# Graph attention with a residual layer norm: the last ten graphs use one bank for attention and output and the other for projections, and the vector work of the final graphs is put in another order

## The edit

`home(t)` becomes bank 0 for all graphs but 127, which has bank 1. All projections of the last ten graphs go to bank 1. TensorE's list after graph 118 follows from that: `attend` waits for `y_read` of the graph ahead of it, `project_qk` and `project_v` wait for `v_done` and `qk_done` of the projection ahead of them. `scores(121)` is put ahead of `attend(119)`, `project_v(127)` a graph earlier, and both transposes of graph 127 ahead of `project_out(126)`. The work of all graphs up to the `project_out` of graph 118 is as it was.

On VectorE, `bias_first` (bias ahead of `keep_oT_lo`) now holds for graph 119 and graph 124, and the `normalise` of graph 118 comes after the bias and the `keep_oT_lo` of the next round. For graph 124 the round ends after `norm_steps`, which is a new name for residual, statistics, mean and variance, and eps. A new list `last_graphs` holds the rest. ScalarE takes the last three exponentials of graph 127 ahead of two copies of graph 126, and GpSimd has a list for the last folds and scalings.

The bank of a graph:

```diff
-TAIL_BANK = (1, 0, 0, 1)
...
 def home(t):
-    return 0 if t <= TAIL else TAIL_BANK[t % QUAD]
+    return 1 if t == BATCH - 1 else 0
```

On TensorE, in `last_graphs`, with t = `TAIL`:

```diff
-                pe.wait_ge(v_done, t + 4)
-                attend(t + 1)
                 pe.wait_ge(oT_lo_done, t + 1)
                 scores(t + 3)
+                wait_y_read(t)
+                attend(t + 1)
                 transpose_probs(t + 2, 0)
                 pe.wait_ge(xT_lo_done, CHUNKS * QUADS)
-                wait_y_read(t)
-                project_qk(LAST, 0, 0)
+                pe.wait_ge(v_done, t + 4)
+                project_qk(LAST, 0, 1)
                 project_out(t + 1)
                 transpose_probs(t + 2, 1)
...
+                for i in range(2, 5):
+                    wait_y_read(t + i - 1)
+                    attend(t + i)
+                    if i == 4:
+                        pe.wait_ge(qk_done, k + 3)
+                    scores(t + i + 2)
+                    transpose_probs(t + i + 1, 0)
+                    pe.wait_ge(qk_done, k + i - 1)
+                    project_v(t + i + 2, 1)
+                    project_out(t + i)
+                    transpose_probs(t + i + 1, 1)
+                    pe.wait_ge(v_done, t + i + 3)
+                    project_qk(LAST, i - 1, 1)
...
                 scores(t + 9)
+                wait_y_read(t + 6)
                 attend(t + 7)
                 transpose_probs(t + 8, 0)
-                wait_y_read(t + 6)
+                pe.wait_ge(v_done, t + 8)
                 project_v(t + 8, 1)
                 project_out(t + 7)
                 transpose_probs(t + 8, 1)
+                pe.wait_ge(v_done, t + 9)
+                project_v(t + 9, 1)
 
                 wait_y_read(t + 7)
                 attend(t + 8)
                 transpose_probs(t + 9, 0)
-                project_v(t + 9, 1)
+                transpose_probs(t + 9, 1)
                 project_out(t + 8)
-                transpose_probs(t + 9, 1)
 
                 attend(t + 9)
                 project_out(t + 9)
```

On ScalarE, in `graph(t)`, where the three exponentials stood behind the two copies before:

```diff
+                if t == BATCH - 3:
+                    exp_trio(t + 2, 3)
                 if more:
                     keep_pT(t + 1, 2)
                     keep_pT(t + 1, 3)
```

VectorE's new list, for t = 125:

```diff
+            def last_graphs():
+                t = BATCH - 3
+                mask_sum(t + 1, 1)
+                for trio in range(4):
+                    bias_trio(t + 2, trio)
+                for step in (mask_reciprocal, mask_live, mask_scale):
+                    step(t + 1, 1)
+                keep_oT_lo(t)
+                keep_v(t + 1, 1)
+                mask_half(t + 2, 0)
+                normalise(t - 1)
+                dve.wait_ge(probs_done, 2 * (t + 1) + 2)
+                mask_half(t + 2, 1)
+                dve.wait_ge(out_done, t)
+                norm_steps(t)
+                keep_v(t + 2, 1)
+                normalise(t)
+                keep_oT_lo(t + 1)
+                norm_steps(t + 1)
+                keep_oT_lo(t + 2)
+                normalise(t + 1)
+                dve.wait_ge(out_done, t + 2)
+                norm_steps(t + 2)
+                normalise(t + 2)
```

And GpSimd's:

```diff
+            def last_graphs():
+                t = BATCH - 3
+                fold_half(t + 2, 0)
+                pool.wait_ge(mask_steps, MASK_STEPS * (t + 1) + 4)
+                fold_half(t + 2, 1)
+                scale_half(t + 1, 1)
+                scale_half(t + 2, 0)
+                scale_half(t + 2, 1)
+                inverse_std(t)
+                add_bo(t + 1)
+                inverse_std(t + 1)
+                add_bo(t + 2)
+                inverse_std(t + 2)
```

More of the change, by code:

```diff
@@ L384, in last_graphs @@
                 project_out(t + 1)
                 transpose_probs(t + 2, 1)
-                wait_y_read(t + 1)
-                attend(t + 2)
-                scores(t + 4)
-                transpose_probs(t + 3, 0)
-                pe.wait_ge(qk_done, k + 1)
-                project_v(t + 4, 0)
-                project_out(t + 2)
-                transpose_probs(t + 3, 1)
-                pe.wait_ge(v_done, t + 5)
-                project_qk(LAST, 1, 0)
-                pe.wait_ge(qk_done, k + 2)
@@ L727, in graph @@
                     keep_oT_lo(g)
-                if more2:
-                    for trio in range(4):
-                        bias_trio(t + 2, trio)
+                for trio in range(4):
+                    bias_trio(t + 2, trio)
                 if bias_first:
                     keep_oT_lo(g)
+                if t == TAIL + 1:
+                    normalise(TAIL)
                 if b == 1 and has_after:
@@ L754, in graph @@
                 if b % 2 == 0 and t <= TAIL:
-                    keep_v(t + 3, turn)
-                if g >= 0:
-                    normalise(g)
-                if more2:
+                    keep_v(t + 3, 1)
+                if t < TAIL + 6:
+                    if g >= 0:
+                        normalise(g)
                     mask_half(t + 2, 1)
                 if t == TAIL:
-                    residual(t)
-                    statistics(t)
-                    mean_variance(t)
-                    add_eps(t)
-                    normalise(t)
+                    norm_steps(t)
+            def last_graphs():
+                t = BATCH - 3
+                mask_sum(t + 1, 1)
+                for trio in range(4):
+                    bias_trio(t + 2, trio)
+                for step in (mask_reciprocal, mask_live, mask_scale):
+                    step(t + 1, 1)
+                keep_oT_lo(t)
+                keep_v(t + 1, 1)
+                mask_half(t + 2, 0)
+                normalise(t - 1)
+                dve.wait_ge(probs_done, 2 * (t + 1) + 2)
+                mask_half(t + 2, 1)
+                dve.wait_ge(out_done, t)
+                norm_steps(t)
+                keep_v(t + 2, 1)
+                normalise(t)
[6 more added lines that the diff above has]
+                normalise(t + 2)
             dve.sem_inc(y_read, 1)
@@ L785, in _ @@
             mask_half(1, 1)
-            for t in range(BATCH):
+            for t in range(BATCH - 3):
                 graph(t)
+            last_graphs()
         @block.gpsimd
```

78 lines of the change are left out of this document (26 added, 52 removed).

## What the kernel has to compute

```python
q = (x @ Wq.T).reshape(B, N, 12, 32); k = (x @ Wk.T).reshape(...)
v = (x @ Wv.T + bv).reshape(...)
a = einsum('bnhd,bmhd->bhnm', q, k) * SCALE + adj[:, None]
a = where(all(a == 0, axis=-1)[..., None], -inf, a)
a = nan_to_num(softmax(a, axis=-1))
o = einsum('bhnm,bmhd->bnhd', a, v).reshape(B, N, 384) @ Wo.T + bo
out = layernorm(x + o)          # over the features, eps 1e-5, no gain
```

## The kernel as it stood

| | us |
|---|---|
| median of 3 runs | 1237.23 |
| lowest and highest of them | 1236.19, 1237.37 |
| the profiled execution | 1235.19 |
| its span, first to last instruction | 1233.4 |
| TensorE busy in the span | 1211.4 (98%) |
| VectorE, ScalarE, GpSimd busy | 1042.1 (84%), 1014.2 (82%), 866.9 (70%) |
| granted TensorE clock, mean | 0.996 of full speed |

### Profiler output for the unedited kernel

One profiled execution on the slowest core, in us unless ns is written; L12 is line 12 of the kernel. 1 busy time (PEld: TensorE's weight loads), 2 busy tenths in 40 slices (PEclk: granted clock), 3 DMA queues, 4 the chain that ended last, 5 costly groups with the idle time before them and its releaser, 6 DMA issues.

```text
span 1233.4 us, 34622 instructions
## 1 busy us (share of the span) xinstructions
PE 1211.4 (98%) x11796; PEld 1063.3 (86%) x11796; DVE 1042.1 (84%) x5094; ACT 1014.2 (82%) x4007; POOL 866.9 (70%) x775
## 2 busy tenths in 40 slices
PE   8999999999999999999999999999999999999896
PEld 7888888888888888888888888888888888888885
DVE  5688888888888888888888888888888888888886
ACT  5888888888888888888888888888888888888775
POOL 1676777777777777777777777777777777777774
PEclk9999999999999999999999999999999999999999
DMA  7022221221221221221222212212212212222100
GB/s 235 8 81 70 72 80 51 83 80 55 87 80 47 86 81 56 80 67 66 80 66 76 81 46 87 80 55 87 80 47 82 86 55 80 62 72 80 61 28 27
DMA packets 58897, 88.87 MB, mean 72 GB/s; under 512 B 3680, under 2 KB 54624, under 8 KB 58720
## 3 DMA queue, kind: packets, MB, share of 16 engines
q1 hardware_dynamic: 58720, 86.65, 21.0%
HBM read 61.47 MB, written 25.17 MB: 70 GB/s over the span
## 4 chain that ended last, share of the span: by engine, by line
PE 95%; DVE 2%; ACT 1%; issue 1%; DMA 0%; POOL 0%; POOLq 0%; SPq 0%; DVEq 0%
PE turn_bank L219 22%; PE turn_bank L221 21%; PE turn_bank L220 21%; PE pT_bank L267 15%; PE score_bank L255 9%; PE turn_bank L285 4%; PE score_bank L285 3%; DVE neg_a L653 1%; ACT probs L520 0%; DMA xT_raw<-xT_dram 0%; DVE out_sb L716 0%; ACT pT L527 0%; DVE xT_lo L628 0%; ACT qkT L512 0%; DVE stats L702 0%
## 5 line engine op out<-in xcount | busy, mean ns | idle before, releaser
L520 ACT ACTIVATE probs<-neg_a,neg_max 128x128 f32<-128x128 f32 x1536 | 596.8, 399 | 4.3 <-DVE neg_max L653 4.3
L811 POOL TENSOR_TENSOR probs<-probs,row_scale 128x768 f32<-128x768 f32 x256 | 376.5, 1471 | 210.9 <-DVE row_scale L681 210.9
L653 DVE CUSTOM_DVE_ANT_0 neg_a<-score_bank,adj_sb 128x128 f32<-128x128 f32 x1536 | 334.5, 286 | 43.6 <-PE score_bank L255 42.7
L804 POOL TENSOR_TENSOR fold<-neg_a 128x384 f32<-128x384 f32 x256 | 283.3, 1107 | 95.3 <-DVE neg_max L653 94.8
L527 ACT ACTIVATE pT<-pT_bank 128x384 f32<-128x384 f32 x512 | 221.1, 486 | 138.3 <-PE pT_bank L267 138.0
L520 ACT ACTIVATION_READ_ACCUMULATOR probs<-neg_a,neg_max 128x1 f32 x1536 | 304.5, 198 | 0.0
L219 PE MATMUL turn_bank<-xT_hi,w_hi 128*128 128x512 f32 (+1 forms) x594 | 240.9, 406 | 1.6 <-DVE w_lo L635 1.6
L221 PE MATMUL turn_bank<-xT_hi,w_lo 128*128 128x512 f32 (+1 forms) x594 | 231.7, 390 | 0.0
L220 PE MATMUL turn_bank<-xT_lo,w_hi 128*128 128x512 f32 (+1 forms) x594 | 230.7, 388 | 0.0
L267 PE MATMUL pT_bank<-ident,probs 128*128 128x128 f32 x1536 | 217.9, 278 | 0.3 <-ACT pT L527 0.3
L267 PEld LDWEIGHTS pT_bank<-ident,probs 128*128 128x128 f32 x1536 | 174.3, 141 | 21.2 <-issue 1.4
(11 more groups left out here) (43 smaller groups left out, 1950.3 us busy)
## 6 DMA issues: line engine op xcount, KB each, us to landing
xT_raw<-xT_dram SPq DMA_DIRECT2D x32, 768.0 KB, 4.9
x_sb<-x_dram SPq DMA_DIRECT2D x32, 768.0 KB, 4.6
out_dram<-out_sb SPq DMA_DIRECT2D x128, 192.0 KB, 1.9
adj_sb<-adj_dram SPq DMA_DIRECT2D x32, 256.0 KB, 3.0
w_raw<-wq_t_dram SPq DMA_DIRECT2D x1, 576.0 KB, 5.7
w_raw<-wk_t_dram SPq DMA_DIRECT2D x1, 576.0 KB, 6.8
w_raw<-wv_t_dram SPq DMA_DIRECT2D x1, 576.0 KB, 7.9
w_raw<-wo_t_dram SPq DMA_DIRECT2D x1, 576.0 KB, 8.6
```

Source lines behind the costliest of these rows:

```text
L520: last = nc.scalar.activation(probs[t % 2][:, u, :], neg_a[t % 2][:, u, :], ACT.Exp, bias=neg_max[t % 2][:, u:u + 1], scale=-1.0, accum_ou ...
L653: last = nc.vector.tensor_tensor_reduce(out=neg_a[t % 2][:, u, :], in0=score_bank[:, trio, c * N:(c + 1) * N], in1=adj_sb[q % 2][:, b, :], ...
L804: nc.gpsimd.tensor_tensor(fold[:, u, :], neg_a[t % 2][:, u, 0:N // 2], neg_a[t % 2][:, u, N // 2:N], ALU.add).then_inc(fold_done, 1)
L811: nc.gpsimd.tensor_tensor(probs[t % 2][:, u, :], probs[t % 2][:, u, :], row_scale[:, u].unsqueeze(2).broadcast_to([P, HALF, N]), ALU.mult) ...
```

## A guess before measuring

The prediction took TensorE's waits in the last graphs, and its clock falling behind them, as the bound. Gains 1.71 + 1.89 + 0.1 + 0.93 + 0 + 1.72 = 6.35, rounded 6.4, off 1237.23 gave 1230.8 us, range 1228.5 to 1234.2.

## On the chip

Run time went down by 0.62%.

The changed kernel takes 1228.45 us (median of 6 runs, 1228.38 to 1228.48). Six runs of the kernel before on the same chip lie between 1234.59 and 1237.37, median 1236.7. The ratio is 0.9938 with a 95% interval of 0.9928 to 0.9948, or 7.7 us less (8.25 between the medians). The profiled execution took 1228.48 us with a span of 1226.6, so the two profiled spans differ by 6.8 us.

A forecast was written before the change was run, and what follows sets the result against it.

The forecast's parts named there:

- The first wait: TensorE's 2.77 us wait ahead of attend(120): with the bias of graph 121 earlier, attend(120) starts 1.71 us earlier.
- The clock and the bank: From attend(120) to attend(121): full clock and no bank wait, less a late keep_v(122), gain 1.89 us.
- rival 2: TensorE's clock falls anyway where it still waits: 1232.4 to 1233.4 us, chance 0.13.
- The 0.44: Between attend(120) and attend(121), the query step waits for keep_v(122) on VectorE, giving back 0.44 us.
- The last graphs: Up to project_out(125): 1.73 us of wait and normalise(124) leave, less 0.8 for GpSimd's hold, gain 0.93 us.
- Rival 1: GpSimd holds no VectorE mask steps, so 0.8 and 0.3 come back: 1229.7 us, chance 0.12.
- One of the forecast's own signs of being wrong: VectorE's mask steps lasting as long as GpSimd's folds would show the forecast wrong.
- Graph 126, put at nothing: From project_out(125) to project_out(126), set by VectorE's list: no gain, between 0.4 better and 1.0 worse.
- For project_out(127): From project_out(126): the 0.66 wait and 1.06 of normalise(126) leave the path, gain 1.72 us.
- The median: The 6.4 us sum taken off the median of the kernel before, 1237.23 us, giving 1230.8 us.
- rival 4: Slower: GpSimd holds both mask halves each round, VectorE needs 10.0 us a round: 1241.8 us, chance 0.07.
- Rival 3: The waits only move, with VectorE's list full at 8.6 us a round; 0.5 us stays: 1236.7 us, chance 0.08.

The follow-up runs named there:

- F: Kernel before with VectorE's bias of graph 121 put ahead of oT_lo(119) and normalise(118), nothing else: 1233.63 us, ratio 0.9978.
- all without F: Changed kernel with oT_lo(119) and normalise(118) again ahead of the bias of graph 121 on VectorE: 1230.54 us, ratio 0.9957.
- The filling: Kernel before with 22 unread matrix products where TensorE waits ahead of attend(120): 1235.47 us, ratio 0.9996.
- E alone: Kernel before with only the end lists of VectorE, ScalarE and GpSimd (graphs 124 to 127), old banks and TensorE list: 1234.80 us, ratio 0.9990.
- the run where the fold came later: Changed kernel with GpSimd's second fold of graph 127 waiting until the factor of graph 126 is written: 1228.49 us.
- the last run: Changed kernel with graph 126's mask steps, add_bo(125), GpSimd's scaling, a queries-and-keys copy and the second mask half's sum (graphs 119 to 123) earlier: 1226.68 us, ratio 0.9922.

## Afterwards

### Why the prediction was right, and where it was not

**The first wait** (1.71 forecast, 1.57 measured) is F's alone: F alone and all without F show it from both sides, and the starts on VectorE's list came out within 0.02 us. The swap of scores(121) and attend(119) cost nothing, as said: the attend starts at 1153.02, and residual(118) had read the bank by 1152.96.

**The clock and the bank** (1.89 and 1.91). The filling showed that the idle time ahead of attend(120) brings the 1.2 GHz level, and 0.73 us of idle time in its place didn't: rival 2 falls. The 0.44 that I put back for keep_v(122) is there, in the round of 8.83. What the forecast did not see is that the bank's part depends on F: on the old banks the copy's wait is 1.21 once the first wait is gone, not 0.69. Read from the trace before, the bank looked like 0.69 us; beside F it is 1.21.

**The last graphs.** For project_out(125) the 0.8 of hold was near the 0.81 that the row shows (0.98 less 0.17), and E alone gives the same 12.28 us, so the term of 0.93 (1.07 measured) was right in size and cause. The Trainium skill, SBUF — State Buffer, section "Who interferes with whom", states the hold as a rule for steps with two SBUF inputs, and that the order of issue decides who waits. The trace agrees: 0.98 us behind a fold that started 0.03 us ahead, and 0.17 us in the run where the fold came later. Rival 1 falls. One of the forecast's own signs of being wrong, mask steps that last as long as GpSimd's folds, is there with this step; but the sum had counted a hold of 0.8 for it, so the sign was set too wide.

Graph 126, put at nothing, gave 0.39. The row that was mispriced is normalise(124):

```profile
1209.68 0.48 DVE L699 TENSOR_SCALAR out_sb<-y_sb,mean_var,inv_std 128x384 f32<-128x384 f32 x1
```

In its new place no addition of GpSimd runs beside it, and its step is 0.40 us (1209.68 to 1210.08) where 1.07 were counted. Against that, the hold of mask_live(127) was 0.65 us and not 0.3.

For project_out(127) the size was right (1.72 and 1.70) but the reason was half of it. I priced the two steps of normalise(126) on VectorE alone. With VectorE's lists alone (E) the piece goes only from 5.71 to 5.26, and with TensorE's list but without VectorE's step it is 5.82. Two chains end at the same output: VectorE's through normalise, and TensorE's through transposes, copies and attend(127). The diff moved both and the forecast named one.

**The median** is the step that failed. The profiled execution was to come to 1228.8 and came to 1228.48. I then took the 6.4 off the median of the runs, 2.04 higher, as if that distance would stay. In the changed kernel it is gone: its six runs lie within 0.1 us, at mean granted clocks of 0.999 to 1.000, and the profiled one is 0.03 from their median. The runs of the kernel before spread over 2.8 us, and with their times go their clocks: of those that came with the experiments, the ones at 0.998 took 1234.55 to 1234.73 us, the ones at 0.994 and 0.995 1236.33 to 1238.14. The waits that the change removes are the ones behind which the clock fell. That it fell at more places in the longer runs, and that this is all of the spread, is an inference from their mean clocks: only the profiled execution has a trace. That the time still comes to the lower end of the range is luck: that end was added up from better bounds for the banks, the hold and graph 126, and of these only the 0.4 of graph 126 came.

**Rivals 3 and 4.** No attend waits for a residual, and of the mask steps behind graph 119 three were held, by 0.25 to 0.81 us, not both halves of each round, so rival 4 did not come. Rival 3's sum of VectorE's steps, 8.6 us a round against 8.41, was nearer to the truth than I gave it: VectorE's round is 8.46 to 8.48 us from oT_lo(120) to oT_lo(123), above TensorE's, and the last run gained 1.0 us by shortening it.

### What to carry to other kernels

Where several engines meet at one point, take the change apart in all combinations before giving each part a price: here the banks with TensorE's list are worth nothing alone and 4.2 us beside the end lists. A term read off one engine's wait can belong to two chains that end together. A wait of TensorE can be paid twice, in itself and in the clock behind it, so read the durations of the rows behind each wait before pricing its end. When the runs of a kernel spread over several us, compare their granted clocks, look for the cause in the waits, and don't expect the distance between the profiled execution and the median to stay.

### What the runs showed of the hardware

The granted clock fell behind waits of 2.6 to 3.2 us in a kernel whose TensorE is busy 98% of the span, but not behind each of them: with F alone project_out(125) came behind 2.63 us and its stretch kept 1.00. And it fell at the last output behind shorter ones: with F alone behind 1.74, with E alone behind 1.19, where the products went from 0.34 to 0.52 us; in the kernel before it kept its level there behind 1.74. What decides between these cases no run shows. Twice the removal of one fall was followed by another further on (the filled wait: 1.23 us gained behind attend(120), nothing that shows in the time; F alone: the last output). Where it fell on the last output, it cost 1.0 to 1.5 us up to the end of the span (8.03 us with E alone, 8.49 with F alone, against 7.02).

A GpSimd instruction over 384 or 768 columns held a VectorE step over 6 columns, of 0.12 to 0.17 us, until it ended: 0.98, 0.82 and 1.11 us. Making GpSimd wait only moved the hold to the next such step (1228.49 us against 1228.45); putting the small steps of graph 126 where GpSimd was idle removed it (1227.65).
